# The last batch's store cut into parts over different sets of DMA engines, in a float32 per-sample matmul kernel

**Trace summary.** One profiled execution on the slowest core, in us unless ns is written; L12 is line 12 of the kernel. 1 busy time (PEld: TensorE's weight loads), 2 busy tenths in 40 slices (PEclk: granted clock), 3 DMA queues, 4 the chain that ended last, 5 costly groups with the idle time before them and its releaser, 6 DMA issues.

```text
span 324.2 us, 2055 instructions
## 1 busy us (share of the span) xinstructions
PE 256.1 (79%) x642; PEld 119.8 (37%) x642; DVE 176.4 (54%) x195; POOL 33.2 (10%) x137
## 2 busy tenths in 40 slices
PE   0069999999698977979499696977969799497970
PEld 0034444444243433434244243433424344243420
DVE  2506777767266661747437364662736657066660
POOL 0021112111011110101111011110101111011000
PEclk9999999999689995999979799997989999689995
DMA  7999999999999999999999999999999999999996
GB/s 299 465 412 441 453 388 404 435 453 417 420 453 437 408 445 449 416 429 453 420 420 453 441 400 453 441 416 437 449 420 424 449 429 416 449 445 412 437 409 254
DMA packets 5332, 137.39 MB, mean 424 GB/s; under 512 B 593, under 2 KB 594, under 8 KB 594
## 3 DMA queue, kind: packets, MB, share of 16 engines
q1 hardware_dynamic: 2592, 70.26, 50.7%
q10 hardware_dynamic: 2738, 67.11, 48.0%
HBM read 70.26 MB, written 67.11 MB: 424 GB/s over the span
## 4 chain that ended last, share of the span: by engine, by line
DMA 62%; PE 33%; DVE 2%; SPq 0%; issue 0%
DMA xs<-x 32%; PE ps_x L141 31%; DMA out<-xs 30%; PE ps_ab L129 2%; DVE xs L176 2%; SPq L82 0%; SPq L80 0%
## 5 line engine op out<-in xcount | busy, mean ns | idle before, releaser
L141 PE MATMUL ps_x<-xs,m 128*128 128x512 f32 x512 | 249.3, 633 | 39.6 <-DMA xs<-x 39.6
L176 DVE TENSOR_TENSOR xs<-ps_x,xs 128x1024 f32<-128x1024 f32 x128 | 156.7, 1224 | 126.5 <-PE ps_x L141 126.5
L141 PEld LDWEIGHTS ps_x<-xs,m 128*128 128x128 f32 x512 | 98.9, 204 | 144.6 <-issue 90.2
L105 POOL COPY aT<-w0T_sb 128x128 f32 x65 | 19.1, 294 | 269.3 <-DVE m L170 253.3
L129 PEld LDWEIGHTS ps_ab<-bi,aT 128*128 128x128 f32 x128 | 24.4, 192 | 30.6 <-issue 29.4
L129 PE MATMUL ps_ab<-bi,aT 128*128 128x128 f32 x128 | 24.9, 276 | 0.0
L170 DVE TENSOR_TENSOR m<-ps_ab,ident 128x128 f32<-128x128 f32 x65 | 18.2, 280 | 3.9 <-PE ps_ab L152 3.9
L106 POOL COPY bi<-w_sb 128x128 f32 x65 | 19.1, 294 | 0.0
L152 PE MATMUL ps_ab<-bi,aT 128*128 128x128 f32 x2 | 0.8, 502 | 18.1 <-POOL bi L106 18.1
L152 PEld LDWEIGHTS ps_ab<-bi,aT 128*128 128x128 f32 x2 | 0.5, 310 | 18.1 <-POOL bi L106 18.1
L165 DVE TENSOR_TENSOR w0T_sb<-ident,w0T_sb 128x4096 f32<-128x4096 f32 x1 | 4.4, 4426 | 2.5 <-DMA w0T_sb<-w 2.5
## 6 DMA issues: line engine op xcount, KB each, us to landing
xs<-x SPq DMA_DIRECT2D x16, 4096.0 KB, 28.0
out<-xs ACTq DMA_DIRECT2D x15, 4096.0 KB, 31.4
out<-xs ACTq DMA_DIRECT2D x4, 1024.0 KB, 10.0
w0T_sb<-w SPq DMA_DIRECT2D x1, 2048.0 KB, 9.3
w_sb<-w SPq DMA_DIRECT2D x1, 1024.0 KB, 4.9
idx_sb<-idx ACTq DMA_DIRECT2D x1, 0.5 KB
```

Of the source, the lines that this page charges most:

```text
L105: nc.gpsimd.tensor_copy(aT[:, k, :], w0T_sb[:, bass.ds(subject, 1), :].rearrange("c a d -> c (a d)"))
L141: last = nc.tensor.matmul(ps_x[:, h, n * BANK:(n + 1) * BANK], m[:, s % 2, :], xs[:, s, col:col + BANK], start=True, stop=True)
L176: return nc.vector.tensor_tensor(xh, ps_x[:, h, :], xh, ALU.add)
```

**Old kernel.**

| what | kernel before |
|---|---|
| device time, median (range) of 3 | 325.95 us (325.55 to 326.43) |
| the profiled execution: device time / span of the trace | 326.01 us / 324.2 us |
| bytes read / written | 70.26 MB / 67.11 MB |
| mean rate over the span | 424 GB/s |
| busy: PE, VectorE, GpSimd | 79%, 54%, 10% |
| stores of L209 | 4 of 1024 KB |

**Task.**

```python
def _L0_cond_ref(x, subjects, weights):      # weights (32, 128, 128)
    w = weights[subjects]
    return jnp.einsum('bct,bcd->bdt', x, w)

def _L1_cond_ref(x, condition, weights):     # weights (16, 128, 128)
    W = weights[condition]
    return jnp.einsum('bct,bcd->bdt', x, W)

x = x + _L0_cond_ref(x, itok_B_0_30, L0_cond_weights)
x = x + _L1_cond_ref(x, itok_B_0_15, L1_cond_weights)
return x                                      # x (64, 128, 2048) float32
```

**Modification.** The first three batches of the last group are stored as before. The last batch's store becomes four DMAs: the first 6 KB of each of the 128 rows, then the last 2 KB of rows 0 to 118, of rows 119 to 124, and of rows 125 to 127. By the description of the change a DMA of 128 rows is spread over all 16 DMA engines, and those of 119, 6 and 3 rows over engines 0 to 6, 0 to 5 and 0 to 2. The final wait counts three DMAs more.

```diff
+    CUT = 3 * BANK
@@
             for n in range(GROUP):
                 b = BATCH - GROUP + n
                 act.wait_ge(half1_added, b + 5)
-                act.dma_start(out[NGROUPS - 1, :, n * T:(n + 1) * T],
-                              xs[:, b % SLOTS, :]).then_inc(x_out_last, 16)
+                start, slot = n * T, b % SLOTS
+                if n < GROUP - 1:
+                    act.dma_start(out[NGROUPS - 1, :, start:start + T], xs[:, slot, :]).then_inc(x_out_last, 16)
+                    continue
+
+                act.dma_start(out[NGROUPS - 1, :, start:start + CUT], xs[:, slot, 0:CUT]).then_inc(x_out_last, 16)
+                for low, high in ((0, 119), (119, 125), (125, 128)):
+                    act.dma_start(out[NGROUPS - 1, low:high, start + CUT:start + T],
+                                  xs[low:high, slot, CUT:T]).then_inc(x_out_last, 16)
             for s in range(GROUPS):
                 act.wait_ge(x_out[s], 16 * len(range(s, NGROUPS - 1, GROUPS)))
-            act.wait_ge(x_out_last, 16 * GROUP)
+            act.wait_ge(x_out_last, 16 * (GROUP + 3))
```

**Forecast.** The prediction took the DMA backlog of one or two late engines to bound the end. With these among 7 to 15, 16 KB less each gains 0.6 us of 326; it forecast 325.5 us, range 324.9 to 326.9 us.

**Outcome.** Run time stayed within half a per cent, up by 0.3%.

| | before | after |
|---|---|---|
| device time, median (range), 22 runs each | 325.81 us (325.46 to 326.76) | 326.76 us (326.52 to 327.83) |
| profiled execution: device time / span | 326.01 / 324.2 us | 326.81 / 325.0 us |
| ratio after / before | | 1.003, 95% interval 1.0025 to 1.0036 |

What follows compares the result with a forecast made beforehand.

Steps and rivals of the forecast that it cites:

- only DMA sets the end: Behind the last addition, which ends at 315.10 us: compute is over, and DMA alone decides when the kernel ends.
- one or two engines lag by some 2 us: At the end of the stores: about two engines of 16 work on after 320.7 us, until about 322.9 us.
- 16 KB are worth 0.6 us: Last batch's store: engines 7 to 15 carry 16 KB less, at 26.6 GB/s 0.6 us earlier.
- the three further issues of ScalarE's queue: Last batch's store: three extra issues, about 0.3 us for the last, fall in time the engines need for the backlog.
- the likelier case: Last batch's store: laggards among engines 7 to 15 end at 322.3 us, a gain of 0.6 us; time 325.5 us.
- Its data's end: End of the stores before the change: the last data moves at about 322.9 us.
- a gain of 0.6 us: End of the stores: laggards among engines 7 to 15 save 0.6 us of 326, 0.2%.
- the other side: Last batch's store: a laggard among engines 0 to 6 makes it slower; chance of over 0.3% slower 0.21.
- rival case: Last batch's store: laggard among 0 to 6 carries 22 KB more, 0.8 to 1.8 us; over 0.3% slower 0.21.
- The upper part: Rival's cost at the last store: the top of 0.8 to 1.8 us, with 19 further small packets.
- 0.05 us for each packet of 2 KB: Small stores of the last batch: estimated extra cost per 2 KB packet, moving the early engines to about 322.3 us.

**Why the prediction was wrong.**

**Main cause.** One DMA engine reaches the last batch some 2 us behind the others, and the time ends when that engine has moved its own bytes. The change stores the last 2 KB of the rows with three small DMAs, over engines 0 to 6, 0 to 5 and 0 to 2; the late engine has a share of the first two and none of the third, so it is one of engines 3 to 5. The change took 8 x 2 KB from it and gave it 18 packets of 2 KB. In the trace its part of the last batch grew from 2.45 us (8 packets of 8 KB at 0.306 us) to 3.30 us (8 of 6 KB at 0.231 us and 18 of 2 KB at 0.080 us), 0.85 us of the 0.95 us measured. With the small parts sent mostly to engines 0 to 2, in the same number of DMAs and packets, the kernel took 325.60 us on the chip where the change took 326.79 us and the kernel before 325.81 us.

**What the prediction had right.** It said that only DMA sets the end, that one or two engines lag by some 2 us, at 26.6 GB/s each, and that 16 KB are worth 0.6 us on the last engine. In the trace before, one engine ends the store ahead of the last 2.13 us behind the ninth of the 16, two others end it 0.96 and 1.22 us behind that ninth, and the late one moves 8 KB in 0.306 us, which is 26.8 GB/s; with the last 2 KB of each row left out, the kernel took 325.06 us against 325.73 us. It also said that the three further issues of ScalarE's queue fall in time that the engines need anyway; the kernel with the small parts mostly on engines 0 to 2, which has the same three issues and loses nothing, agrees.

**The step that failed.** It took the late engines to lie among 7 to 15, which the change relieves by 16 KB each, as the likelier case, and so gave 325.5 us, 0.3 us below the 325.81 us measured before; the kernel became 0.95 us slower, because the late engine lies among 0 to 6. It had said itself that the rows don't tell which engines are late. Nine engines against seven are weak odds: the likeliest time should not have hung on them. The profile's windows count engines by their share and don't name them, and in the kernel before every load and store of `x` goes over all 16 engines. The changed kernel has DMAs that leave engines out, and the pattern of small packets (17, then 1, none of the third DMA) names the group at once. Two numbers of the prediction were off and did not decide it. Its data's end, 322.9 us, was 323.3 us, since the last packet starts in the window that it read and ends later. And a gain of 0.6 us from the 325.95 us that it started from gives 325.35 us, not 325.5 us.

**The size of the other side.** Its rival case, a late engine among 0 to 6, was priced at 0.8 to 1.8 us and 327.2 us; measured were 0.95 us and 326.76 us. The bytes were right but for 2 KB (20 KB more, not 22). The upper part came from 0.05 us for each packet of 2 KB on top of its share of a big one, which no run shows. A packet of 2 KB takes 0.080 us where a quarter of 0.306 us is 0.0765 us: 0.0035 us more. With 20 KB at 0.85 us the rival case would have given 326.8 us.

**Other reasons ruled out.** If the three further DMAs or the 128 small packets had cost the time, every kernel with them would have lost it. With the small parts over all 16 engines, in 384 packets, the ratio to before was 1.0005 (0.9993 to 1.0017), and with the parts at half the width, in the same packets, 1.0013 (1.0003 to 1.0024), against 1.003 for the change; the second is a loss of 0.42 us, about half, for half the bytes.

**What to carry to other kernels.**

When a kernel ends in a DMA backlog, look at the last microseconds in fine windows: a share of 1/16 means one engine, and the end is set by its own bytes over its own rate, not by the total over all engines. Before taking bytes away from some engines and giving them to others, find out which one is late; an uneven DMA does that by itself, since its small packets mark the engines that have a share. Bytes moved to the late engine cost their full time (20 KB, 0.85 us), and with up to 34 KB more on each of engines 0 to 2, which are done early, the kernel lost nothing (ratio 0.9996, 0.9987 to 1.0005). That need not hold for every split: with 26 KB more on each of engines 0 to 3, 36 of the 128 packets of 2 KB took 0.1 to 0.45 us in the trace, and those engines ended last.

**What the runs showed of the hardware.**

One of the 16 engines is slower than the others. In the kernel before, from 120 to 240 us, each engine moved 99 packets of 32 KB. On fifteen of them every packet took 1.213 us, 120.09 us in all; on one, 65 of the packets took longer, 1.214 to 1.269 us, and all of them 121.13 us, 0.9% more. The lag grows with each group. How far the completion packet of this engine lies behind the ninth of the 16, for the loads of groups 5 to 16 of the kernel before (us):

```
load   5    6    7    8    9    10   11   12   13   14   15   16
lag    0.31 0.47 0.63 0.79 0.96 1.16 1.32 1.49 1.68 1.84 1.99 2.13
```

A constant lag would have come from the start of the kernel; 0.14 to 0.20 us for each group of 4 MB loaded and 4 MB stored is a rate. For loads 5 to 8 another engine is further behind, by a constant 0.96 us; behind the last stores two others lag, by 0.96 and 1.22 us. The Trainium skill, in "DMA: Bandwidth & Descriptors", section "Latency and other measured facts", says that engines 7 and 15 are usually slower than the rest in traces, and ascribes that with reserve to the descriptor rings of DMAs that GpSimd issues. Here SyncE and ScalarE issue the DMAs, and the measurement differs: in the change's traces the late engine is one of 3 to 5, by its small packets. Kernels with other splits leave 3 or 4 on a second chip and 4 to 13 on a third, so it is number 4 if it is the same on every chip, which is not shown. Why it is slow is open.
